# Matmul order of the first two key groups, and where context 0 stands in the queues of ScalarE and VectorE

### Which function is being tuned?

```python
def _layernorm(x, axis=-1, eps=1e-05):
    m = jnp.mean(x, axis=axis, keepdims=True)
    v = jnp.var(x, axis=axis, keepdims=True)
    return (x - m) / jnp.sqrt(v + eps)
...
        q = _nan_clean(proj(hs, Wq, bq, S))
        k = _nan_clean(proj(at, Wk, bk, T))      # at: the context, 8 batches x 375 x 512
...
    x = x + jnp.tanh(g_xattn[0]) * _L0_xattn_ref(_layernorm(x, axis=-1), ctx_2048, mask_BxS2_ik0, ...)
```

### What was edited?

TensorE takes the 16 matmuls with the context's high half of both groups first and then the eight with its low half. The wait for the context's low half stands between them. ScalarE rounds the context before it saves x tile 0, and VectorE makes the context's low half before that of x tile 0. The number of instructions stays as it is, and so do the operands of each matmul.

```diff
             ln_transposes(0)
             ln_transposes(1)
+            first = [[(piece(wk0, k, g * P, P), piece(ctx[0], k, 0, TE)) for k in range(KC)] for g in range(2)]
+            pe.wait_ge(c_high, 1)
+            pe.wait_ge(w_low, nth("wk0a"))
+            for g in range(2):
+                for k, (w, c) in enumerate(first[g]):
+                    mm(ps[:, key_bank(0, g), 0:TE], w[0], c[0], start=k == 0, stop=False)
+                    mm(ps[:, key_bank(0, g), 0:TE], w[1], c[0], start=False, stop=False)
             pe.wait_ge(c_low, 1)
-            pe.wait_ge(w_low, nth("wk0a"))
-            keys_T(0, 0)
-            keys_T(0, 1)
+            for g in range(2):
+                for k, (w, c) in enumerate(first[g]):
+                    last = mm(ps[:, key_bank(0, g), 0:TE], w[0], c[1], start=False, stop=k == KC - 1)
+                last.then_inc(kT_mm, 1)
             ln_transposes(2)
             ln_transposes(3)
...
             high("wk0a", wk0_part[0], wk0a_ld)
+            context_high(0)
             ln_save(0)
-            context_high(0)
             ln_save(1)
...
             low("wk0a", wk0_part[0])
+            context_low(0)
             ln_low(0)
-            context_low(0)
             ln_low(1)
```

### What did one profiled run look like?

One profiled execution on the slowest core, in us unless ns is written; L12 is line 12 of the kernel. 1 busy time (PEld: TensorE's weight loads), 2 busy tenths in 40 slices (PEclk: granted clock), 3 DMA queues, 4 the chain that ended last, 5 costly groups with the idle time before them and its releaser, 6 DMA issues.

```text
span 892.2 us, 15883 instructions
## 1 busy us (share of the span) xinstructions
PE 874.2 (98%) x6704; PEld 722.3 (81%) x6704; DVE 485.9 (54%) x782; ACT 348.2 (39%) x509; POOL 151.2 (17%) x148
## 2 busy tenths in 40 slices
PE   5999999999999999999999999999999999999997
PEld 5978888888888888788999888898898887777655
DVE  6645444455444546884344354646756577775225
ACT  5643333343433334664243310445642555552210
POOL 0023222222322223110100000013004222222110
PEclk9999999999999999999999999999999999999999
DMA  9011010101020103059800000235502699998837
GB/s 350 18 36 36 1 36 1 36 1 36 1 83 2 36 7 114 1 123 287 288 1 1 11 37 1 95 83 199 193 3 94 226 385 365 349 361 290 299 129 259
DMA packets 32167, 108.74 MB, mean 122 GB/s; under 512 B 3906, under 2 KB 5954, under 8 KB 28386
## 3 DMA queue, kind: packets, MB, share of 16 engines
q1 hardware_dynamic: 26562, 89.35, 29.1%
q0 software_dynamic: 4672, 16.82, 5.7%
q10 hardware_dynamic: 864, 1.57, 0.5%
HBM read 89.02 MB, written 18.71 MB: 121 GB/s over the span
## 4 chain that ended last, share of the span: by engine, by line
PE 93%; DVE 3%; DMA 2%; ACT 1%; issue 1%; SPq 0%; DVEq 0%; ACTq 0%; POOLq 0%
PE ps L661 23%; PE ps L662 21%; PE ps L663 21%; PE ps L1186 6%; PE ps L745 3%; PE ps L1172 3%; PE ps L760 2%; PE ps L980 2%; PE ps L979 2%; PE ps L978 2%; PE ps L793 1%; PE ps L732 1%; DMA land_c<-in_ctx 1%; DMA arena<-token_rows 1%; PE ps L1012 1%; PE ps L1148 1%
## 5 line engine op out<-in xcount | busy, mean ns | idle before, releaser
L661 PE MATMUL ps<-arena_r 128*125 128x512 f32 (+2 forms) x544 | 203.8, 375 | 3.6 <-DVE arena_r L1615 3.3
L662 PE MATMUL ps<-arena_r 128*125 128x512 f32 (+2 forms) x544 | 198.3, 365 | 0.0
L663 PE MATMUL ps<-arena_r 128*125 128x512 f32 (+2 forms) x544 | 198.0, 364 | 0.0
L661 PE MATMUL ps<-hT,arena_r 128*128 128x448 f32 (+1 forms) x368 | 136.3, 370 | 0.7 <-DVE hT L1645 0.3
L662 PE MATMUL ps<-hT,arena_r 128*128 128x448 f32 (+1 forms) x368 | 134.9, 367 | 0.0
L663 PE MATMUL ps<-hT,arena_r 128*128 128x448 f32 (+1 forms) x368 | 134.9, 367 | 0.0
L661 PEld LDWEIGHTS ps<-arena_r 128*125 128x125 f32 (+1 forms) x544 | 102.0, 188 | 21.4 <-DVE arena_r L1615 3.7
L663 PEld LDWEIGHTS ps<-arena_r 128*125 128x125 f32 (+1 forms) x544 | 101.9, 187 | 13.8
L662 PEld LDWEIGHTS ps<-arena_r 128*125 128x125 f32 (+1 forms) x544 | 102.1, 188 | 12.2
L1260 ACT ACTIVATE arena<-arena,mbias,mscale 125x448 f32<-125x448 f32 x96 | 66.2, 753 | 99.3 <-DVE arena L1721 99.3
L1721 DVE TENSOR_SCALAR arena<-ps 125x1344 f32<-125x1344 f32 x32 | 49.8, 1556 | 61.4 <-PE ps L745 61.4
(11 more groups left out here) (255 smaller groups left out, 1299.4 us busy)
## 6 DMA issues: line engine op xcount, KB each, us to landing
land_e<-in_e SPq DMA_DIRECT2D x16, 1408.0 KB, 7.9
arena<-in_e SPq DMA_DIRECT2D x21, 512.0 KB, 7.3
sorted_rows<-arena POOLq DMA_DIRECT2D x1, 7453.0 KB, 58.9
arena<-in_e SPq DMA_DIRECT2D x5, 1408.0 KB, 6.5
land_c<-in_ctx SPq DMA_DIRECT2D x8, 752.0 KB, 4.4
arena<-sorted_rows SPq DMA_DIRECT2D x21, 257.0 KB, 10.7
land_w<-in_gu SPq DMA_DIRECT2D x8, 512.0 KB, 16.7
arena<-in_e SPq DMA_DIRECT2D x21, 192.0 KB, 10.3
```

Source lines behind the costliest of these rows:

```text
L661: mm(into, a[0], w[0], start=begins and i == 0, stop=False)
L662: mm(into, a[0], w[1], start=False, stop=False)
L663: last = mm(into, a[1], w[0], start=False, stop=ends and i == len(operands) - 1)
```

### How long did it take before?

| what | us |
|---|---|
| median of 3 runs | 891.49 (890.45 to 891.59) |
| the profiled execution, its own time | 893.92 |
| its span in the trace | 892.2 |
| TensorE matmuls busy | 874.2 (98%) |
| VectorE busy | 485.9 (54%) |
| ScalarE busy | 348.2 (39%) |
| TensorE's longest waits | 7.1 for the first x tile, 3.3 for the context's low half |
| TensorE busy from 23.1 to 42.0 | 18.70 of 18.90 |
| TensorE busy from 42.0 to 80.0 | 37.98 of 38.00 |
| chain of waits, whole span, by engine | PE 93%, DVE 3%, DMA 2%, ACT 1% |

### What did the forecast say?

TensorE, hardly waiting from 12.37 us, was taken as the bound: a 1.75 us earlier key start shrinks to 0.8 us at x tile 3's norm, queries come 1.1 us sooner, 891.5 - 1.1 = 890.4 us, range 889.5 to 891.5.

### Did it help?

Change in run time: -0.26%.

The changed kernel took 889.10 us (median of 22 runs), the kernel before 891.08 us in the same comparison (22 runs). The ratio is 0.9974, with a 95% interval of 0.9965 to 0.9983: faster by 2.3 us by the ratio, 2.0 us by the medians.

A forecast was written before the change was run, and what follows sets the result against it.

The forecast's parts named there:

- the context's high half can't start sooner than 9.10 us: ScalarE's rounding of the context: it waited for the transfer, so it starts at 9.10 us with or without the change.
- the forecast 22.4: Start of the query matmuls after the change: near 22.4 us in place of 23.50.
- the kernel before starts its queries at 23.50 us: Baseline of the forecast: queries waited for wq0's second low half until 23.36 us and started at 23.50.
- The forecast of 1.1 us: Whole saving claimed: queries start 1.1 us sooner, taking the kernel from 891.5 to 890.4 us.
- VectorE pays 0.6 us: x tile 0's low half moves behind the wait for the context and pushes all that follows on VectorE by 0.6 us.
- 0.8 of 1.75 us are left: First key matmul starts 1.75 us earlier; after the wait for x tile 3's norm, key group 2 starts 0.8 us earlier.
- the forecast 17.55: End of x tile 3's norm on VectorE: near 17.55 us, where before it ended at 16.94.
- the second low half of `wq0` is no longer last: ScalarE and VectorE get to it some 1.5 us sooner, so the queries no longer wait for it.
- the new gap: Wait of about 0.8 us ahead of tile 3's transposes; could return ten matmuls to 0.31 us pitch, costing 1.5 us: 891.9 us.
- behind the queries the saving stays: Behind the queries' start TensorE is busy without gaps, so the 1.1 us is kept to the end.

### Why was the prediction right in direction and too small in size?

**The main cause.** The kernel became 2.0 us faster by the medians (891.08 to 889.10) because TensorE takes the matmuls that need only the context's high half without waiting for the low half (its first key matmul starts at 10.05 us instead of 12.37), and so starts the queries about 2 us sooner: at 21.64 and 21.63 us in two traces of the changed kernel, at 23.50 and 24.30 in two of the kernel before, and at 23.61 in one with only two matmuls of each step exchanged. With the wait for the context's low half put back ahead of all 24 matmuls, and all else of the change kept, the queries started at 23.99 us, the kernel took 891.14 us, and the ratio was 0.9993 (0.9978 to 1.0008), against 0.9974 (0.9965 to 0.9983) and 0.9982 (0.9971 to 0.9992) for the change. The medians lie 2.0 us apart, though the intervals of the ratios overlap at their ends: the early start carries the saving.

**Said: the context's high half can't start sooner than 9.10 us, since it waits for its transfer. Wrong; this step failed.** It took the landing of one execution for a fixed time. The transfer was issued at 2.02 or 2.03 us in all ten traces. It landed 7.0 us later in two of them, the first trace of before and the one with the new matmul order alone, and 6.2 to 6.6 us later in the other eight. With x tile 0's save still ahead of it, ScalarE then started on the context at 8.79 to 8.95 us in three traces, with no wait for the transfer: there the save held it up. With the context ahead of that save it started at 8.28 to 8.54 us in five traces, always behind a wait for the transfer of 0.49 to 0.77 us. In the changed kernel the start at 8.54 instead of 9.10 moved all that follows by 0.56 us, and is most of the 0.76 us by which the queries came sooner than the forecast 22.4; the other 0.2 us are two terms taken slightly too long (the transposes of x tile 3 and the 24 matmuls of key groups 2 and 3, 0.1 us each). The two new places alone gave no measurable time (1.0006, 0.9993 to 1.0020), the new matmul order alone 0.9990 (0.9971 to 1.0009), the two together 0.9974 and 0.9982.

**Said: the kernel before starts its queries at 23.50 us. Too early for its usual execution.** The number of key matmuls at the 0.31 us distance isn't fixed: with unchanged instructions it was 11 in one trace and 19 in another, and each of them delays the old order's queries by 0.14 us. By the mean of the three traces in which TensorE waits as before and ScalarE and VectorE keep their old order (23.50, 24.30 and 23.61; few for a mean) the queries start at 23.8. The forecast of 1.1 us, 0.76 us from the earlier queries after and 0.3 us from the later queries before make 2.16 us; measured were 2.0 and 2.3 by the medians of the two comparisons.

**Said: VectorE pays 0.6 us, and x tile 3's norm becomes the new wait, so that 0.8 of 1.75 us are left. Right, and it is also why the slow matmuls count for less after the change.** x tile 3's norm ended at 16.98 us for the forecast 17.55, which is the forecast with the context 0.56 us earlier. The wait is there (0.70 and 0.18 us in the two traces). It holds the queries back, but it also takes in slow matmuls, those at the 0.31 us distance: with 10 of them the queries started at 21.64, with 14 at 21.63. In the old order such a difference of four is 0.56 us. The Trainium skill, "TensorE: Matmul & The Clock Gate", part "What's actually happening", says that one and the same kernel shows 6, 11 or 14 matmuls at the lower clock from run to run; the traces here agree that it varies: 11 and 19 in two of the kernel before, 10 and 14 in two of the changed one.

**Said: the second low half of `wq0` is no longer last. Right, but narrowly in one of two traces.** It was done at 20.94 us, with the queries at 21.64, where 10 matmuls were slow. Where 14 were, it was done at 21.45, with the queries at 21.63. Before the change the queries started 0.14 us behind its end, so about 14 slow matmuls are as many as the new order takes in without a cost (an estimate from these four times).

**Said: the new gap may bring the 0.31 us distance back for ten matmuls. It didn't.** Behind the waits of 0.70 and 0.18 us key group 2's matmuls stand 0.17 us apart.

**Said: behind the queries the saving stays. Borne out as far as the traces can show it.** The scores' 24 matmuls near 290 us start 267.14 to 267.59 us behind the first query matmul in all ten traces, with early and with late queries. Over the whole rest single traces can't show it: from the queries to the end they took 864.4 to 870.1 us. Of the 6.2 us between the two profiled spans 1.86 lie ahead of the queries. Another 0.5 us lie in the 24 matmuls near 290 us (1.44 against 0.93 us). Another 2.1 us lie in the stretch that ends at the start of the feed-forward's second product (114.51 against 112.43 us), and a second trace of the unchanged kernel took 112.71 us there: chance. A further 1.1 us lie in the expert stage, the second layer's feed-forward (108.04 against 106.91). It took 106.93 us in the kernel before with two matmuls of each step exchanged, and 109.57 us in the changed kernel with a late start and 13 transposes in the wait: it doesn't go with the change.

**What stays open.** When TensorE was kept busy with 13 transposes in the wait of the kernel before, the queries started at 21.77 us, but the kernel took 891.86 us against 891.62 (ratio 1.0013, 0.9983 to 1.0042); with the same transposes in the changed kernel, and the wait for the low half put back ahead, the queries started at 21.38 and it took 890.32 against 891.45 (0.9982, 0.9964 to 1.0001). From the queries to the end these two traces took longest, 870.1 and 869.4 us. Both are among the five with a long expert stage (108.66 and 109.57 us), and in both the 24 matmuls near 290 us took 1.7 us to the next matmul, against 0.9 to 1.4 us in the other eight. Whether the transposes cost this, or two executions fell badly, wasn't settled.

### What carries over to other kernels?

A time at which a transfer lands in one trace isn't a property of the kernel: where work stands behind both a transfer and another instruction, price it with each of the two last. Count how much of the chain ahead of a stage runs at TensorE's lower clock; that share varies from execution to execution, and an order that lets it pass in the shadow of another engine's work saves it as far as the shadow reaches, here to about 14 matmuls. For a change worth 2 us in 890 the milestones in the stage and the medians of many runs decide; the difference of the two spans was almost three times as large as the saving.

### What did the runs show of the hardware?

TensorE stood at the lower of its two clocks for between 3.3 us (from 10.05) and 6.0 us (12.05 to 18.06) after its first key matmul: 376 columns at a distance of 0.31 us are the level of 1.2 GHz, and at 0.17 us they come to 2.2, nearest the level of 2.4. The profile's granted clock reads 1.00 in both stretches; this is the view by windows of the changed kernel, around the change of pace (busy time and number of instructions of each engine, granted clock, DMA share, GB/s):

```profile
10.00:13.30 3.30, 3.25 (x10) 3.25 (x11) 3.27 (x4) 0.97 (x2) 0.00 (x0) 1.00 1.11 378
13.30:15.70 2.40, 2.40 (x15) 2.40 (x15) 2.29 (x7) 1.81 (x4) 0.00 (x0) 1.00 0.95 389
```

So the pace has to be read from the distance of the starts: 10 matmuls start in the first 3.3 us and 14 in the next 2.4 (the view counts 15 there, with one that reaches over from the first stretch). With thirteen small transposes in the wait, 2.56 and 2.68 us of work right behind the transposes of x tiles 0 and 1, no key matmul stood at 0.31 us, in both kernels that had them.

The first transfer of the context, issued at 2.02 or 2.03 us, landed 6.2 to 6.6 us later in eight of the ten traces and 7.0 us later in two.

The scatters of the expert stage (indirect transfers that write rows of tokens) landed 6.1 to 6.7 us behind their issue in five of the ten traces and 7.5 to 7.8 us in the other five, by the median from 715 to 770 us of each trace; the stage takes 106.8 to 106.9 us with the first and 108.0 to 109.8 us with the second. What chooses between them wasn't found: neither the change, nor the matmul list, nor the start of the queries sets it alone.
